# Ranking and scattering tokens per batch in a mixture-of-experts kernel on one core, with the shared expert of two batches moved

### What does this kernel compute?

```python
def attn(x):                                      # x: (4, 512, 256)
    Q, K, V = relu(proj(Wq, bq)), relu(proj(Wk, bk)), proj(Wv, bv)   # 16 heads of 16
    Q, K = Q * decay, K * decay                   # decay = exp(-pos / n)
    KV, Ksum = einsum('bhnd,bhne->bhde', K, V), K.sum(axis=2)
    out = einsum('bhnd,bhde->bhne', Q, KV) / (einsum('bhnd,bhd->bhn', Q, Ksum)[..., None] + EPS)
    return out @ Wo.T + bo
def ffn(x):                                       # x: (2048, 256)
    topk_w, topk_ids = top_k(softmax(x @ w_gate), 2)
    combine = one_hot_sum(topk_ids, topk_w / topk_w.sum(-1, keepdims=True))
    act = silu_and_mul(einsum('th,ehf->etf', x, w_gate_up))
    routed = einsum('te,eth->th', combine, einsum('eti,eih->eth', act, w_down))
    return routed + silu_and_mul(x @ w_sh_gate_up) @ w_sh_down
x = layernorm(x + attn(x)); x = layernorm(x + ffn(x))
```

### Which lines change?

The table in DRAM gets one fixed region of 2,176 rows per expert, so that a row's place no longer depends on the counts of the other experts, and each batch is ranked by itself on top of the counts of the batches before it. GpSimd scatters batch 0 among the weight splits, batches 1 and 2 ahead of the low half of the last batch, and batch 3 after it. The five fills of the whole table become one spare tile and eight tiles of padding, written at rows read from a register; every expert tile is loaded from a row in a register, tag included, and VectorE works out each tile's result rows ahead of its low half. The shared expert of batches 2 and 3 is computed after the expert tiles, and the final sums are ordered around it.

```diff
-NSLOT = NT * P
+REG = TOK + P
+SPARE = NE * REG
...
-                if i < FILLS:
-                    if i == 0:
-                        sp.wait_ge(S["fill_made"], 1)
-                    n = NT // FILLS
-                    sp.dma_start(x_scat[i * n * P:(i + 1) * n * P, :].rearrange("(a p) d -> p a d", p=P),
-                                 fill.unsqueeze(1).broadcast_to([P, n, DT])).then_inc(S["zero_in"], 16)
+                if i == 3:
+                    sp.wait_ge(S["fill_made"], 1)
+                    sp.dma_start(x_scat[SPARE:SPARE + P, :], fill[:, :]).then_inc(S["spare_in"], 16)
...
+            sp.wait_ge(S["pads_out"], 1)
+            for e in range(NE):
+                pad = sp.value_load(pad_row[0:1, e:e + 1], min_val=0, max_val=SPARE - P)
+                sp.dma_start(x_scat[bass.ds(pad, P), :], fill[:, :]).then_inc(S["pads_in"], 16)
...
+            sp.wait_ge(S["pads_in"], 16 * NE)
+            sp.wait_ge(S["spare_in"], 16)
+            sp.wait_ge(S["rows_out"], 1)
+            def load_tile(j, u):
+                if j >= RING:
+                    sp.wait_ge(S["xe_lo_out"], j - RING + 1)
+                row = sp.value_load(row_i[0:1, RING - 1 + j:RING + j], min_val=0, max_val=SPARE)
+                sp.dma_start(xg[:, u, :], x_scat[bass.ds(row, P), :]).then_inc(xg_in[u], 16)
+            for j in range(NT):
+                load_tile(j, j % RING)
...
+            def ranks(b):
+                pe.wait_ge(S["hot_out"], b + 1)
+                if b >= 2:
+                    pe.wait_ge(S["r_out"], T)
+                    pe.wait_ge(S["base_out"], b)
+                o = bank[4 if b < 2 else 5][:, 0:(TB + 1) * NE]
+                h = hot_m[:, b * TB * NE:(b + 1) * TB * NE]
+                mm(o[:, 0:TB * NE], tri[:, :], h, start=True, stop=False, skip_group_check=True)
+                for s in range(1, TB + 1):
+                    last = mm(o[:, s * NE:], ones[:, :], h[:, 0:(TB + 1 - s) * NE], start=False, stop=(s == TB),
                               skip_group_check=True)
                 last.then_inc(S["rank_mm"], 1)
...
                     attend(b, range(0, 2))
+                    if b >= 2:
+                        ranks(b - 2)
...
+                    ranks(b - 2)
                     shared_gu(0, 0, part=1)
-                    pe.wait_ge(S["x1f_out"], KD * (NB - 2))
+                    x1_transposed(b - 1)
+                    attend(b, range(2, TB))
...
+            shared_gu(0, 2)
             x1_transposed(NB - 1)
-            pe.wait_ge(S["x1f_out"], KD * (NB - 1))
+            ranks(NB - 2)
...
+            ranks(NB - 1)
             shared_gu(1, 0, part=1)
             shared_gu(1, 1)
-            pe.wait_ge(S["r_out"], T)
+            pe.wait_ge(S["base_out"], NB)
             shared_dn(0)
-            for b in (1, 2):
+            for b in range(1, EARLY_B):
+                if b >= 2:
+                    shared_gu(b, 0)
+                    shared_gu(b, 1)
...
-                shared_gu(b + 1, 0)
-                shared_gu(b + 1, 1)
                 shared_dn(b)
...
+            pe.wait_ge(S["he_lo_out"], NT)
+            shared_gu(EARLY_B, 0)
+            shared_gu(EARLY_B, 1)
+            for b in range(EARLY_B, NB):
+                shared_gu(b, 2)
+                shared_gu(b, 3)
+                if b + 1 < NB:
+                    shared_gu(b + 1, 0)
+                    shared_gu(b + 1, 1)
+                pe.wait_ge(S["ey_out"], NT)
+                shared_dn(b)
...
+            shared_sg(2, 0)
+            shared_hh(2, 0)
+            shared_sg(2, 1)
+            shared_hh(2, 1)
+            shared_sg(2, 2)
+            shared_hh(2, 2)
+            weigh_second(0)
+            weigh_second(1)
+            shared_sg(2, 3)
+            shared_hh(2, 3)
+            weigh_second(2)
+            weigh_second(3)
+            shared_sg(3, 0)
+            weigh_second(4)
+            weigh_second(5)
+            shared_sg(3, 1)
+            shared_hh(3, 0)
+            shared_hh(3, 1)
+            weigh_second(6)
+            weigh_second(7)
...
+                link(v.tensor_copy(ix_f[:, ts, :], top_i[:, ts, 0:TOPK]))
+                es = slice(b * TB * NE, (b + 1) * TB * NE)
+                iota = cst[:, C_IOTA:C_IOTA + NE].unsqueeze(1).broadcast_to([P, TB, NE])
+                for j in range(TOPK):
+                    last = v.tensor_tensor(hot[:, j, es].rearrange("p (t e) -> p t e", t=TB), iota,
+                                           ix_f[:, ts, j:j + 1].broadcast_to([P, TB, NE]), ALU.is_equal)
+                link(last)
+                v.tensor_tensor(hot_m[:, es], hot[:, 0, es], hot[:, 1, es], ALU.add).then_inc(S["hot_out"], 1)
+                v.tensor_copy(x1[:, ts, D], cst[:, C_TOK + b * TB:C_TOK + (b + 1) * TB]).then_inc(S["tags_out"], 1)
+                v.tensor_copy(x1[:, ts, D + 1], ix_f[:, ts, 0]).then_inc(S["tags_out"], 1)
...
+            def slots(b):
+                dve.wait_ge(S["rank_mm"], b + 1)
+                o = bank[4 if b < 2 else 5]
+                ts, es = slice(b * TB, (b + 1) * TB), slice(b * TB * NE, (b + 1) * TB * NE)
+                v.tensor_tensor(base[:, b + 1, :], o[:, TB * NE:(TB + 1) * NE], base[:, b, :], ALU.add)
+                ins = v.tensor_tensor(pos[:, es].rearrange("p (t e) -> p t e", t=TB),
+                                      o[:, 0:TB * NE].rearrange("p (t e) -> p t e", t=TB),
+                                      base[:, b, :].unsqueeze(1).broadcast_to([P, TB, NE]), ALU.add)
+                ins.then_inc(S["base_out"], 1)
+                dve.wait_ge(S["base_out"], b + 1)
+                link(v.tensor_tensor(hot[:, :, es], hot[:, :, es], pos[:, es].unsqueeze(1).broadcast_to([P, TOPK, TB * NE]),
+                                     ALU.mult))
+                link(v.tensor_reduce(slot_f[:, :, ts], hot[:, :, es].rearrange("p j (t e) -> p j t e", e=NE), AX.X, ALU.add))
+                v.tensor_copy(slot[:, :, ts], slot_f[:, :, ts]).then_inc(S["slots_out"], 1)
...
+                v.tensor_copy(pad_row[:, :], base[:, NB, :]).then_inc(S["pads_out"], 1)
...
                 kvm_out(b)
+                if b >= 2:
+                    top_two(b - 2)
                 for t in range(TB):
                     o_out(b, t)
                     if b >= 1 and t == 1:
                         x1_norm(b - 1)
-                if b >= 2:
-                    top_two(b - 2)
+                    if b >= 2 and t == 2:
+                        slots(b - 2)
                 ot_lo_out(b)
...
+            top_two(b - 2)
             for t in range(TB):
                 o_out(b, t)
                 if t == 1:
-                    top_two(b - 2)
+                    slots(b - 2)
...
+                v.scalar_tensor_tensor(dst[:, bass.ds(j, 1)], xg[:, u, D + 1:DT], te_f[:, bass.ds(j + (RING - 1), 1)],
+                                       xg[:, u, D:D + 1], ALU.not_equal, ALU.add).then_inc(S["dst_out"], 1)
...
+            def combine(i):
+                b = i // TB
+                dve.wait_ge(S["add_out"], i + 1)
+                r = x1[:, i, 0:D]
+                v.scalar_tensor_tensor(r, pair[i // UNIT][:, i % UNIT, 0, :], w_top[:, 0, i:i + 1], r, ALU.mult, ALU.add
+                                       ).then_inc(S["acc_out"], 1)
...
+            for c in range(CS):
+                shared_h(2, c)
+                shared_lo(2, c)
+            for i in range(4):
+                combine(i)
+            last_moments(0)
+            shared_h(3, 0)
+            combine(4)
+            combine(5)
+            shared_h(3, 1)
+            combine(6)
+            combine(7)
+            last_moments(1)
+            for i in range(8, 12):
+                combine(i)
+            shared_out(2)
+            shared_lo(3, 0)
+            shared_lo(3, 1)
+            last_moments(2)
             for c in range(2, CS):
                 shared_h(3, c)
                 shared_lo(3, c)
-            for n in range(T // UNIT):
-                combine(n)
+            for i in range(12, 16):
+                combine(i)
+            shared_out(3)
+            last_moments(3)
...
+            def scatter(b):
+                pool.wait_ge(S["slots_out"], b + 1)
+                pool.wait_ge(S["tags_out"], 2 * (b + 1))
+                pool.wait_ge(S["x1_out"], TB * (b + 1))
+                for t in range(b * TB, (b + 1) * TB):
+                    for j in range(TOPK):
+                        pool.indirect_dma_start(out=x_scat,
+                                                out_offset=bass.IndirectOffsetOnAxis(ap=slot[:, j, t:t + 1], axis=0),
+                                                in_=x1[:, t, :], in_offset=None).then_inc(S[f"scattered{b}"], 16)
+            per = -(-NCH // (NB - 1))
             split_x_lo(1)
             done = 0
-            for b in range(NB):
+            for b in range(NB - 1):
                 for n in range(per):
-                    if done < NCH:
-                        split_chunk(done)
```

(153 more changed lines are left out.)

122 lines of the change are left out of this document (37 added, 85 removed).

### What did one profiled run look like?

How to read it: one execution, slowest core, us unless ns; L and a number is a source line. 1 busy time by engine, 2 the same in 40 slices (tenths; PEclk the granted TensorE clock), 3 DMA queues, 4 the chain that set the end, 5 groups by cost and what they waited for, 6 DMA issues and landing times.

```text
span 268.2 us, 4877 instructions
## 1 busy us (share of the span) xinstructions
PE 228.3 (85%) x1425; PEld 195.9 (73%) x1425; DVE 152.0 (57%) x512; ACT 123.8 (46%) x313; POOL 141.9 (53%) x186
## 2 busy tenths in 40 slices
PE   8799999899789695999999992889999999878600
PEld 3388798698688595879889890879999999657300
DVE  2915476355865769286451621466655666339991
ACT  3253604903641635423622300467677777535463
POOL 0045573798258603307777771056666666616870
PEclk9999999999999977799999998699999999999975
DMA  6999976124202000002222324636555553149226
GB/s 176 373 302 300 334 221 223 40 78 117 81 1 82 0 0 0 0 2 79 102 99 99 116 103 118 83 101 184 150 163 175 156 170 118 50 147 381 103 83 231
DMA packets 30619, 35.80 MB, mean 134 GB/s; under 512 B 8321, under 2 KB 23298, under 8 KB 30597
## 3 DMA queue, kind: packets, MB, share of 16 engines
q1 hardware_dynamic: 26592, 26.55, 33.4%
q0 software_dynamic: 3456, 8.43, 9.1%
q10 hardware_dynamic: 548, 0.53, 0.6%
HBM read 19.70 MB, written 16.85 MB: 136 GB/s over the span
## 4 chain that ended last, share of the span: by engine, by line
PE 52%; DVE 17%; POOL 13%; issue 8%; ACT 5%; DMA 3%; ACTq 0%; POOLq 0%; DVEq 0%; SPq 0%
PE bank L357 13%; POOL x_slots L1334 12%; PE bank L359 11%; PE bank L358 11%; PE bank L609 4%; DVE x L1238 3%; PE bank L398 3%; PE bank L461 2%; PE bank L412 2%; DVE stat L1242 2%; PE bank L630 2%; ACT x L741 2%; DMA k_sb<-in_batt 2%; DVE ot_lo L1000 1%; PE bank L437 1%
## 5 line engine op out<-in xcount | busy, mean ns | idle before, releaser
L1339 POOL DMA_INDIRECT y_pairs<-x_t,dst x40 | 39.6, 990 | 34.3 <-issue 18.1
L357 PE MATMUL bank<-wf_hi,ot_hi 128*128 x120 | 41.6, 347 | 2.3 <-DVE ot_lo L1174 1.9
L1334 POOL DMA_INDIRECT x_slots<-x,slot x32 | 32.0, 1000 | 17.1 <-issue 9.4
L358 PE MATMUL bank<-wf_lo,ot_hi 128*128 x120 | 34.4, 286 | 0.0
L359 PE MATMUL bank<-wf_hi,ot_lo 128*128 x120 | 34.3, 286 | 0.0
L1174 DVE TENSOR_TENSOR ot_lo<-bank,ot_hi 128x256 fp32r<-128x256 f32 x40 | 16.9, 424 | 19.6 <-ACT ot_hi L831 19.5
L357 PEld LDWEIGHTS bank<-wf_hi,ot_hi 128*128 128x128 f32 x120 | 23.2, 194 | 6.1 <-issue 4.1
L357 PE MATMUL bank<-x1t_hi,wf_hi 128*128 128x512 f32 x64 | 26.5, 415 | 0.5 <-ACT x_t L846 0.5
L359 PE MATMUL bank<-x1t_hi,wf_lo 128*128 128x512 f32 x64 | 25.8, 403 | 0.0
L358 PE MATMUL bank<-x1t_lo,wf_hi 128*128 128x512 f32 x64 | 25.7, 401 | 0.0
L1299 POOL TENSOR_TENSOR wf_lo<-stage,wf_hi 128x512 fp32r<-128x512 f32 x18 | 23.2, 1287 | 1.4
(11 more groups left out here) (179 smaller groups left out, 611.1 us busy)
## 6 DMA issues: line engine op xcount, KB each, us to landing
x_slots<-x_t SPq DMA_DIRECT2D x5, 1032.0 KB, 11.2
o_sb<-x_slots SPq DMA_DIRECT2D x40, 128.0 KB, 2.2
stage<-in_wffn SPq DMA_DIRECT2D x18, 256.0 KB, 2.8
x<-in_x SPq DMA_DIRECT2D x4, 512.0 KB, 7.4
out<-x SPq DMA_DIRECT2D x8, 256.0 KB, 2.1
xt_raw<-in_xT SPq DMA_DIRECT2D x3, 512.0 KB, 7.8
x<-in_watt SPq DMA_DIRECT2D x4, 256.0 KB, 6.2
k_sb<-y_pairs SPq DMA_DIRECT2D x2, 512.0 KB, 4.9
```

The costliest lines, as they stand in the source:

```text
L357: mm(o, w_hi, m_hi, start=start, stop=False, **more)
L358: mm(o, w_hi, m_lo, start=False, stop=False, **more)
L1334: pool.indirect_dma_start(out=x_scat, out_offset=bass.IndirectOffsetOnAxis(ap=slot[:, j, t:t + 1], axis=0), in_=x1[:, t, :], in_offset=Non ...
L1339: pool.indirect_dma_start(out=y_scat, out_offset=bass.IndirectOffsetOnAxis(ap=dst[:, j:j + 1], axis=0), in_=ey[:, u, :], in_offset=None, b ...
```

### What were the times without the change?

| | before |
|---|---|
| median of 3 runs | 270.21 us (270.07 to 274.31) |
| profiled execution, its own time | 270.07 us |
| span of its trace | 268.2 us |
| busy: PE (TensorE) / DVE (VectorE) / ACT (ScalarE) / POOL (GpSimd) | 228.3 / 152.0 / 123.8 / 141.9 us |
| chain that ended last, by engine | PE 52%, DVE 17%, POOL 13%, issue 8%, ACT 5%, DMA 3% |
| mean granted TensorE clock, share of full speed | 0.949 |

### What was expected?

The prediction took a serial stretch of scatters on GpSimd to bound the kernel, with the gain in idle TensorE time behind it. A gain of 23 us less 9 for the tail and some 3 for ranking gave 259 us, range 252 to 268.

### Did it help?

New time over old: 1.0188, so slower.

| | before | changed |
|---|---|---|
| median of 12 runs | 270.23 us (268.06 to 274.31) | 277.73 us (272.96 to 279.45) |
| ratio to before, 95% interval | | 1.0188 (1.0118 to 1.0259) |
| profiled execution, span of its trace | 270.07, 268.2 us | 277.19, 275.4 us |

The kernel became slower, by the interval by 1.2 to 2.6%. The ratio is taken over the lower runs of each kernel, so it reads less than the 2.8% between the medians; the profiled execution is one of those near the median.

What follows compares the result with a forecast made beforehand.

Steps and rivals of the forecast that it cites:

- A gain of 11 us: Whole kernel: experts starting 23 us earlier, less 9 for the longer tail, less some 3 for ranking; near 11 us.
- The scatters are a serial stretch on GpSimd, but TensorE has work meanwhile: Before the experts: 32 scatters run serially from 120.75 to 161.2 us, while shared batches fill most of TensorE's wait.
- The experts start 23 us earlier: From scatters to experts: only the last batch's eight scatters need the last ranks, so experts start about 143 instead of 166.
- The tail grows by 9 us, from 38 to 47: After the experts: two shared batches moved there lengthen the tail from 38 us to an estimated 47.
- the 35 us of work: In the tail: two shared batches are 34 us of TensorE, and VectorE's adds, statistics and shared halves some 35.
- the end behind the last matmul: At the kernel's end: norm and stores stay behind the tail's work, 12 us with TensorE idle.
- The expert phase keeps its pace, 1.43 us a tile: Expert tiles: 14 tiles in 20 us as before, with the small row operation and register-addressed loads hidden.
- The rival: Expert tiles: new loads wait, a tile takes 1.9 us, forty add 19, ending at 278 us; slower given 0.09.
- The ranking costs TensorE 3 us in the attention stages: Attention stages: ranking batches 0 and 1 inside them stalls TensorE for some 3 us more.

### Why was the prediction wrong?

A gain of 11 us was forecast and the kernel lost 7.5 us. Two things made that, the first the missing gain, the second the loss.

The gain wasn't there because the work that was moved behind the experts came back in full: from the last slots to the experts it was 20.0 us less, and the tail was 18.3 us more. With the shared expert's batches and the final sums put back where they had been, and all else of the change kept, the tail was back at 33.3 us and the kernel took 278.74 us, where the change took 277.73. What the early scatters alone won on the way to the experts in that run was 3.9 us.

The main cause of the measured loss is the ranking that was put into the attention stages. The last batch's slots came 7.2 us later (127.0 us, not 119.8), which is the whole difference of the two traces. With the ranking of batches 0 and 1 and the norm of batch 2 taken out of VectorE's way there, and batch 0's scatters put behind GpSimd's weight splits, the kernel ran at 0.9994 of the time before (0.9925 to 1.0063), against 1.0188 (1.0118 to 1.0259) for the change. By the medians of all runs it was 1.1% above the kernel before (272.58 and 269.62 us), and the change 2.8%. With the shared work put back as well it took 274.31 us, ratio 1.0042 (0.9960 to 1.0123).

So most of the loss is shown to lie there, and about 1% may remain. Two things keep the shares open: three moves were made at once, and 4.4 of the 6.4 us that the slots came earlier are TensorE's busy time, at a granted clock of 0.99 in place of 0.95. Its idle time there fell only from 19.8 to 17.8 us, not to the 12.9 of before.

- *The scatters are a serial stretch on GpSimd, but TensorE has work meanwhile.* Right. GpSimd left the chain, and TensorE's one wait for scatter and load, 5.1 us, went away.
- *The experts start 23 us earlier.* In the traces it was 12.8 us (155.5 for 168.3), since the last slots came 7.2 us later; from there to the first expert matmul it was 20.0 us less. But it is no gain by itself: that stretch had 6.2 us of idle TensorE in 48.5, and has 4.9 in 28.5. What left it was work, 18.6 us of TensorE, and that work had to be done elsewhere.
- *The tail grows by 9 us, from 38 to 47, since the moved work fits into TensorE's idle time.* This is the step that failed. It grew by 18.3 us, from 33.1 to 51.4. TensorE's busy time in it rose by 20.4 us and its idle time fell only from 18.7 to 16.6: of the idle time before, 14.1 us lay behind the last matmul, where sums, norm and stores follow, and the moved work could not fill it. The sum had two errors. The 38 us were counted from 230 us, when TensorE still had expert tiles for 3 us and the last result scatter was 5 us off; counted as the 47 were, the tail before was some 5 us shorter. And a wait of 7.5 us came ahead of the last 48 matmuls, which the forecast didn't have; the 35 us of work were sized right (34.9 on TensorE), and the end behind the last matmul took 9 us, not 12.
- *The expert phase keeps its pace, 1.43 us a tile.* Nearly: 68.5 us in place of 66.8, result scatters 1.62 us apart in place of 1.54. The rival, in which a tile takes 1.9 us and the kernel ends at 278 us, is not what happened: that it named the measured time is luck.
- *The ranking costs TensorE 3 us in the attention stages.* Right in mechanism, too small in size: 6.9 us more idle time ahead of the last slots. Two things came together there. First, work in front: at the start of the last attention stage VectorE made batch 2's norm factors (before, GpSimd did) and the top two of batch 1 ahead of the outputs, and TensorE waited 5.2 us for `kvm`, the masked product of keys and values that the outputs need. Second, that norm took 7.8 us for some 2.4 us of work, while GpSimd ran tensor operations beside it. With GpSimd made to wait the norm took 2.4 us, but the next VectorE instructions were stretched in its place and the time hardly moved (276.89 us). With the norm on GpSimd again the slots came 3.6 us earlier; with the top two, the ranks and batch 0's scatters moved as well, 6.7.

So a gain near 11 us was forecast, as 23 less 9 less 3; the traces have 20.0 less 18.3 less 1.7 less 7.2.

### What carries over to other kernels?

Where a wait is already filled with work of the busiest engine, shortening the wait is worth at most that engine's idle time in it (6.2 us here, of which 3.9 were won with the shared work left in place), whatever the wait's length. Moving the filling work behind the wait moves it, and its price at the new place is to be counted in full, unless that engine has idle time there that the work can reach: idle time behind the last matmul is none. A step that is "only" some small VectorE instructions has to be placed by who waits behind it in the same queue: with a norm and a top two ahead of an attention stage's outputs, and their ranks, the median was 2.8% above the kernel before, without them 1.1%. Look also at what GpSimd runs at that moment.

### What did the hardware show that was not expected?

Small VectorE instructions stretched up to nearly 20 times beside GpSimd's tensor operations. Timelines of VectorE and of GpSimd in the changed kernel:

```profile
86.01 0.16 DVE L219 TENSOR_TENSOR nw<-nw 128x4 f32<-128x4 f32 x1
86.21 3.10 DVE L220 SCALAR_TENSOR_TENSOR nw<-nw 128x4 f32<-128x4 f32 x1
89.34 0.51 DVE L218 SCALAR_TENSOR_TENSOR nw<-nw 128x4 f32<-128x4 f32 x1
89.89 0.16 DVE L219 TENSOR_TENSOR nw<-nw 128x4 f32<-128x4 f32 x1
90.08 1.11 DVE L220 SCALAR_TENSOR_TENSOR nw<-nw 128x4 f32<-128x4 f32 x1
```

```profile
86.75 2.53 POOL L1309 TENSOR_TENSOR x1t_lo<-x_t,x1t_hi 128x512 fp32r<-128x512 f32 x2
89.22 0.61 POOL L1301 CAST wf_hi<-stage 128x512 fp32r<-128x512 f32 x1
89.91 1.27 POOL L1303 TENSOR_TENSOR wf_lo<-stage,wf_hi 128x512 fp32r<-128x512 f32 x1
```

An instruction on 4 elements a partition ends at 89.31 us, right after GpSimd's pair of subtractions (89.28), and the next long one at 91.19, right after GpSimd's next (91.18). Beside the indirect DMAs of the scatters the same instructions kept 0.16 to 0.24 us, in the last batch's norm at 112 to 115 us. The Trainium skill, "SBUF — State Buffer", section "SBUF: two separate sides", says that VectorE and GpSimd share a pair of ports as an exclusive lock for a whole instruction, and that VectorE instructions with two SBUF inputs are among those that need it. The trace agrees: 3.10 us in place of 0.16, and 0.16 again when GpSimd was made to wait for the norm. That the row of 3.10 us starts 0.5 us ahead of the recorded start of GpSimd's pair, and outlasts both subtractions and not one, stays open.

TensorE's granted clock fell where TensorE had waited. Busy time by stretch of the changed kernel, in the last attention stage and in the tail:

```profile
90.00:95.00 5.00, 0.97 (x4) 0.97 (x5) 4.69 (x19) 1.68 (x4) 2.99 (x3) 0.81 0.00 0
95.00:100.00 5.00, 4.83 (x22) 3.83 (x21) 3.88 (x24) 0.85 (x2) 0.00 (x0) 0.51 0.01 3
...
257.80:263.60 5.80, 5.80 (x27) 5.80 (x28) 1.63 (x5) 5.01 (x10) 2.32 (x10) 0.50 0.65 223
263.70:266.30 2.60, 2.60 (x22) 2.46 (x21) 0.33 (x1) 0.00 (x0) 0.00 (x0) 1.00 0.32 108
```

TensorE was busy 0.97 us of five while it waited for `kvm`, and then worked through most of the next five at the lower of its two levels, 1.2 GHz (0.51 of full speed on the mean). In the tail, after the wait of 7.5 us, 27 matmuls took 5.8 us at 0.50, and the next 22, of the same shape, 2.6 us at 1.00. So a wait of VectorE's making was paid a second time in slower matmuls, in the tail with some 2.6 us (an estimate: 27 times the difference of 0.21 and 0.12 us). The change didn't bring this in. The kernel before has such a stretch around its wait of 2.8 us for the last batch's normed rows,

```profile
105.00:110.00 5.00, 3.73 (x13) 3.35 (x14) 2.53 (x10) 2.91 (x7) 0.00 (x0) 0.50 0.00 0
```

and up to the last slots its mean granted clock was 0.96, the changed kernel's 0.95.
